# Graph network on one core: eight row buffers, schedule registers loaded ahead, the mean's factor in a matmul operand, a copy made by a transfer, an addition moved to POOL

## What was changed

The load of sorted edge rows in edge stage 1 uses eight buffers in place of four. The schedule's registers of DVE's edge loop are loaded four at a time during the loop, ahead of their use, and the wait for gathered rows stands at every fourth step in place of every eighth. In layers 2 and 3 the sums' factor -1/32 is in PE's operand (minus_mean in place of ident), and in layers 0 and 1 in the centring instruction, so the scaling instruction L1791/L1798 goes. In node stage 1 the copy of the sums into node_in[s][1] (L1821) is a transfer by SP, behind the load of the chunk's rows. In node stage 3 the addition of the plain rows (L1745) is made by POOL, and the order of DVE's parts in layers 2 and 3 is new.

```diff
+
+        def eights(eng, body):
+
+            for s, m in product(range(2), range(4)):
+                body(0, s, m)
+            with eng.Fori(1, NG // 8 - 1) as i:
+                for s, m in product(range(2), range(4)):
+                    body(i, s, m)
+            for s, m in product(range(2), range(4)):
+                body(NG // 8 - 1, s, m)
+            for m in range(NG % 8):
+                body(NG // 8, 0, m)
...
-        N_STEPS = 2
+        N_STEPS = 1
...
 
-            def load_by_dst(i, m):
-
+            def load_by_dst(i, s, m):
+                r, g = 4 * s + m, 8 * i + 4 * s + m
                 if not (isinstance(i, int) and i == 0):
-                    sp.wait_ge(with_attr, 4 * (i - 1) + m + 1)
-                n = len(quad_tiles(i, m))
-                sp.dma_start(edge_rows[m][:, 0:n, :].rearrange("p t w -> p (t w)"),
-                             by_dst.rearrange("(p t) w -> p (t w)", p=P)[:, ds((4 * i + m) * (G * RW), n * RW)]
-                             ).then_inc(by_dst_in[m], 16)
+                    sp.wait_ge(with_attr, g - 7)
+                n = G - UNUSED if octet_last(i, s, m) else G
+                sp.dma_start(edge_rows[r][:, 0:n, :].rearrange("p t w -> p (t w)"),
+                             by_dst.rearrange("(p t) w -> p (t w)", p=P)[:, ds(g * (G * RW), n * RW)]
+                             ).then_inc(by_dst_in[r], 16)
 
...
                                      table(xt[1], D)[:, ds(c * D, n * D)]).then_inc(n_in[s], 16)
+                        sp.dma_start(node_in[s][1].rearrange("p c w -> p (c w)")[:, 0:n * D],
+                                     xs_flat[:, ds(c * D, n * D)]).then_inc(h_in[s], 16)
                     elif l == 3:
                         wait(sp, n_added, added_at(l, i, s) - 1)
                         sp.dma_start(node_in[s][0].rearrange("p c w -> p (c w)")[:, 0:n * D],
...
             after_places(sp)
-            quads(sp, load_by_dst)
...
-                def add_attr(i, m):
-                    n = len(quad_tiles(i, m))
-                    pool.wait_ge(x_at[m], quad_moved(0, i + 1, m))
-                    nc.gpsimd.tensor_tensor(xg[m][:, 0:n, :], xg[m][:, 0:n, :], edge_rows[m][:, 0:n, 0:D],
+                def get_sorted(i, s, m):
+                    r, n = 4 * s + m, G - UNUSED if octet_last(i, s, m) else G
+                    pool.wait_ge(from_at, 8 * i + r + 1)
+                    pool.sem_inc(pool_turns, 1)
+                    for t in range(n):
+                        nc.gpsimd.indirect_dma_start(xg[m][:, t, :], None, xt[1],
+                                                     bass.IndirectOffsetOnAxis(at_four[r][:, t:t + 1], 0),
+                                                     bounds_check=bound[NT - 1], oob_is_err=True).then_inc(x_at[m], 16)
+
+                def add_attr(i, s, m):
+                    r, n = 4 * s + m, G - UNUSED if octet_last(i, s, m) else G
+                    pool.wait_ge(x_at[m], quad_moved(0, 2 * i + s + 1, m))
+                    nc.gpsimd.tensor_tensor(xg[m][:, 0:n, :], xg[m][:, 0:n, :], edge_rows[r][:, 0:n, 0:D],
                                             ALU.add).then_inc(with_attr, 1)
 
-                def body(i, m):
-                    if not (isinstance(i, int) and 4 * i + m < 2):
-                        get(i, m)
-                        if l == 1:
-                            add_attr(i - (m < 2), (m + 2) % 4)
+                def body_sorted(i, s, m):
+                    r = 4 * s + m
+                    if not (isinstance(i, int) and 8 * i + r < 2):
+                        get_sorted(i, s, m)
+                        r_old = (r + 6) % 8
+                        add_attr(i - (r < 2), r_old // 4, r_old % 4)
 
                 after_nodes(pool, l - 1)
-                get(0, 0)
-                get(0, 1)
-                quads(pool, body)
                 if l == 1:
-                    add_attr(QUADS, 0)
-                    add_attr(QUADS, 1)
+                    get_sorted(0, 0, 0)
+                    get_sorted(0, 0, 1)
+                    eights(pool, body_sorted)
+                    add_attr(NG // 8, 0, 0)
+                    add_attr(NG // 8, 0, 1)
+                else:
+                    quads(pool, get)
...
 
+                def add(i, s, n):
+
+                    pool.wait_ge(n_in[s], loaded(l, i, s))
+                    pool.wait_ge(n_scaled, scaled_at(l, i, s) + 1)
+                    pool.sem_inc(pool_turns, 1)
+                    nc.gpsimd.tensor_tensor(
+                        x_of(i, s, n), x_of(i, s, n),
+                        node_in[s][0].rearrange("p c w -> p (c w)")[:, 0:n * D].rearrange("p (c w) -> p c w", w=D),
+                        ALU.add).then_inc(n_added, 1)
+
                 def body(i, s, n):
-                    if l == 3 and behind(i, s):
-                        scale(*behind(i, s))
+                    if l == 3:
+                        if behind(i, s):
+                            scale(*behind(i, s))
+                        add(i, s, n)
                     if l < 3 and before(i, s):
                         finish(*before(i, s))
 
...
                 def stage(i, m):
-                    if l == 1:
-                        n = len(quad_tiles(i, m))
-                        cs = ds((4 * i + m) * G, n)
-                        act.wait_ge(by_dst_in[m], 16 * (i + 1))
-                        nc.scalar.activation(src_row[:, cs], edge_rows[m][:, 0:n, D], ACT.Relu)
-                        copy(keys[:, cs, 1:3], edge_rows[m][:, 0:n, D + 1:RW])
-                        nc.scalar.activation(at_four[m][:, 0:n], edge_rows[m][:, 0:n, D], ACT.Relu).then_inc(from_at, 1)
-                    else:
-                        copy(at_four[m][:, :], src_row[:, ds((4 * i + m) * G, G)]).then_inc(from_at, 1)
+                    copy(at_four[m][:, :], src_row[:, ds((4 * i + m) * G, G)]).then_inc(from_at, 1)
 
                 def body(i, m):
                     g = 4 * i + m
                     n = len(quad_tiles(i, m))
                     act.wait_ge(x_at[m], quad_moved(l - 1, i + 1, m))
-                    to = sent[:, ds(g * G, n), 0:D]
-                    if l == 1:
-                        act.wait_ge(with_attr, g + 1)
-                        nc.scalar.activation(to, xg[m][:, 0:n, :], ACT.Relu).then_inc(sent_at, 1)
-                    else:
-                        copy(to, xg[m][:, 0:n, :]).then_inc(sent_at, 1)
+                    copy(sent[:, ds(g * G, n), 0:D], xg[m][:, 0:n, :]).then_inc(sent_at, 1)
                     if not quad_last(i, m, 4):
                         stage(i + 1, m)
 
+                def stage_sorted(i, s, m):
+                    r, g = 4 * s + m, 8 * i + 4 * s + m
+                    n = G - UNUSED if octet_last(i, s, m) else G
+                    cs = ds(g * G, n)
+                    act.wait_ge(by_dst_in[r], 16 * (i + 1))
+                    nc.scalar.activation(at_four[r][:, 0:n], edge_rows[r][:, 0:n, D], ACT.Relu).then_inc(from_at, 1)
+                    nc.scalar.activation(src_row[:, cs], edge_rows[r][:, 0:n, D], ACT.Relu)
+                    copy(keys[:, cs, 1:3], edge_rows[r][:, 0:n, D + 1:RW])
+
+                def body_sorted(i, s, m):
+                    r, g = 4 * s + m, 8 * i + 4 * s + m
+                    n = G - UNUSED if octet_last(i, s, m) else G
+                    act.wait_ge(x_at[m], quad_moved(0, 2 * i + s + 1, m))
+                    act.wait_ge(with_attr, g + 1)
+                    nc.scalar.activation(sent[:, ds(g * G, n), 0:D], xg[m][:, 0:n, :],
+                                         ACT.Relu).then_inc(sent_at, 1)
+                    if not (isinstance(i, int) and g + 4 >= NG):
+                        stage_sorted(i + s, 1 - s, m)
+
                 after_nodes(act, l - 1)
                 for m in range(4):
-                    stage(0, m)
-                quads(act, body)
+                    if l == 1:
+                        stage_sorted(0, 0, m)
+                    else:
+                        stage(0, m)
+                if l == 1:
+                    eights(act, body_sorted)
+                else:
+                    quads(act, body)
 
             for l in (1, 2, 3):
                 edges(l)
...
             def mlp(i, s, n):
-                pe.wait_ge(m_h, 2 * i + s + 1)
+                pe.wait_ge(h_in[s], 16 * (i + 1))
                 for a, *rest in zip(*(steps_at(i, s, n, lag) for lag in range(4))):
                     turn(*a, s)
...
-                        last = nc.tensor.matmul(psum[:, 3 * s + m, 0:w * D], ident[:, :],
-                                                mean.unsqueeze(2).to_broadcast([P, w, D]), start=False, stop=True)
+                        sums = small[:, s, 5, m * (512 // D):m * (512 // D) + w]
+                        last = nc.tensor.matmul(psum[:, 3 * s + m, 0:w * D], minus_mean[:, :],
+                                                sums.unsqueeze(2).to_broadcast([P, w, D]), start=False, stop=True)
```

(142 more changed lines are left out.)

## The computation

```python
# layer 1: only the last of the five GINE layers reaches the output
msg = relu(x[src] + edge_attr); agg = segment_sum(msg, dst)
h = (1 + eps) * x + agg
x = layernorm(x + relu(relu(h @ W1.T + b1) @ W2.T + b2))
# layer 2
x = layernorm(x + segment_sum(x[src], dst) / max(deg, 1))
# layer 3
x = layernorm(x + segment_sum((x * cj)[src], dst) * ci)
```

## Baseline

| | before |
|---|---|
| median of 3 runs (lowest to highest) | 4460.71 us (4454.24 to 4465.26) |
| profiled execution, its span | 4457.44 us, 4455.4 us |
| busy PE, DVE, ACT, POOL | 2774.8, 3618.0, 985.5, 3204.5 us |
| edge stage 1: last work of POOL, of DVE | 2822.9, 2869.3 us from the start |
| node stage 1: from one copy L1821 to the next in the chain of waits (2978.95, 2989.92) | 10.97 us |
| edge stage 3: last gather issued, last addition of DVE | 4282.3, 4297.9 us |
| store of a chunk (768 KB), load of a chunk in layers 1 and 3, median to landing | 5.7, 5.1 us |

### Profiler output for the unedited kernel

The page is one execution under the profiler, slowest core; times in us unless marked ns, Lnnn a source line. Parts: engine busy times, 40 slices in busy tenths (PEclk is TensorE's granted clock), DMA queues, the critical chain, the costliest instruction groups (busy, mean ns, idle before and its releaser), DMA issues.

```text
span 4455.4 us, 58459 instructions
## 1 busy us (share of the span) xinstructions
PE 2774.8 (62%) x9670; PEld 1570.7 (35%) x9670; DVE 3618.0 (81%) x10238; ACT 985.5 (22%) x2529; POOL 3204.5 (72%) x2914
## 2 busy tenths in 40 slices
PE   5777777777777760000037777775777775777766
PEld 5555555445555440000013333452333332333322
DVE  6899999899899888662048888797888887888888
ACT  3223333233333222231001111263000022000002
POOL 6677777777777777777778888267777744777770
PEclk8755555555555555555567777897888888888888
DMA  8400000000000005332111111142000023000025
GB/s 261 137 13 13 13 13 13 12 13 13 13 13 13 13 13 164 123 124 56 26 22 24 24 24 24 28 135 79 12 12 12 12 89 149 12 12 12 12 64 172
DMA packets 194920, 221.21 MB, mean 50 GB/s; under 512 B 111661, under 2 KB 169916, under 8 KB 194874
## 3 DMA queue, kind: packets, MB, share of 16 engines
q1 hardware_dynamic: 55706, 167.50, 11.2%
q0 software_dynamic: 87584, 46.82, 6.7%
q10 hardware_dynamic: 51584, 6.41, 0.9%
HBM read 114.29 MB, written 106.23 MB: 49 GB/s over the span
## 4 chain that ended last, share of the span: by engine, by line
POOL 31%; issue 17%; DVE 7%; DMA 4%; ACT 1%; PE 1%; DVEq 1%; POOLq 0%; SPq 0%; ACTq 0%
POOL xg L789 20%; POOL by_dst L777 9%; DMA edge_rows<-by_dst 3%; DVE small L1807 1%; DVE small L1788 1%; POOL xg L796 1%; DMA x<-arena 1%; DVE xs L1745 1%; DVE arena L1821 0%; ACT arena L985 0%; DVE small L1816 0%; ACT at_four L1107 0%; DVE xs L1927 0%; DVE xs L1775 0%; ACT small L996 0%
## 5 line engine op out<-in xcount | busy, mean ns | idle before, releaser
L1286 PE MATMUL psum<-arena 128*128 128x256 f32 (+1 forms) x2928 | 1207.0, 540 | 1100.6 <-DVE arena L1916 1095.4
L789 POOL DMA_INDIRECT xg<-x,at_four x1173 | 1226.3, 1045 | 352.4 <-issue 317.6
L1286 PEld LDWEIGHTS psum<-arena 128*128 128x128 f32 x2928 | 562.9, 240 | 1746.2 <-DVE arena L1916 1744.0
L1914 DVE TENSOR_SCALAR arena<-row_no,keys 128x128 f32<-128x128 f32 x1464 | 418.1, 286 | 445.3 <-ACT arena L1118 235.8
L1916 DVE SCALAR_TENSOR_TENSOR arena<-attr,keys,arena 128x256 f32 (+1 forms) x1464 | 710.8, 486 | 3.3
L1927 DVE TENSOR_TENSOR xs<-xs,psum 128x256 f32 x1470 | 604.1, 411 | 1.7 <-DVE xs L1927 1.1
L777 POOL DMA_INDIRECT by_dst<-edge_rows,at_four x391 | 444.4, 1137 | 131.8 <-issue 118.6
L730 POOL DMA_INDIRECT xg<-in_x_dram,at_four x303 | 312.9, 1033 | 113.6 <-issue 91.2
L1210 PE MATMUL psum<-w_b,arena 32*128 32x160 f32 x784 | 342.3, 536 | 0.0
L1208 PE MATMUL psum<-w_a,arena 128*128 128x160 f32 x784 | 328.7, 521 | 1.2 <-ACT arena L924 1.2
L938 ACT ACTIVATE arena<-arena,one 128x512 bf16<-128x512 bf16 x392 | 250.7, 710 | 139.5 <-DVE arena L1540 139.5
(11 more groups left out here) (213 smaller groups left out, 4711.9 us busy)
## 6 DMA issues: line engine op xcount, KB each, us to landing
x<-arena SPq DMA_DIRECT2D x48, 768.0 KB, 5.7
xg<-x,at_four POOLq DMA_INDIRECT x1173, 2.4
state_even<-arena SPq DMA_DIRECT2D x16, 840.0 KB, 5.7
state_odd<-arena SPq DMA_DIRECT2D x16, 840.0 KB, 7.6
arena<-state_even SPq DMA_DIRECT2D x16, 840.0 KB, 4.4
arena<-state_odd SPq DMA_DIRECT2D x16, 840.0 KB, 7.1
arena<-x SPq DMA_DIRECT2D x16, 768.0 KB, 5.1
x_plain<-arena SPq DMA_DIRECT2D x16, 768.0 KB, 3.2
```

Of the source, the lines that this page charges most:

```text
L789: nc.gpsimd.indirect_dma_start(xg[m][:, t, :], None, xt[l], bass.IndirectOffsetOnAxis(at_four[m][:, t:t + 1], 0), bounds_check=bound[NT - ...
L1286: nc.tensor.matmul(bank(b, HB * w), picked[b], spread_flat[b][:, 0:HB * w], start=True, stop=True).then_inc(step_out, 1)
L1914: v.tensor_scalar(picked[b], row_no[:, :], keys[:, ds(t, 1), 1], None, ALU.is_equal)
```

## Expected

POOL and DVE were taken to bound the edge stages, with DVE ending edge stage 1 and fullest in node stage 2. Terms -36 -12 -17 -19 +50 gave -34 us, 4427 us; range 4388 to 4470.

## On the chip

Change in run time: +1.6%.

The changed kernel took 4534.90 us (median of 4 runs, 4530.33 to 4544.43) against 4462.99 us of the kernel before on the same chip: ratio 1.0164, 95% interval 1.0138 to 1.0191. It is slower by 72 us; 34 us faster had been forecast.

The account below looks back on a forecast made before the run.

Parts of the forecast that it names:

- Node stage 1 loses, +50 us: Node stage 1: transfer, three PE steps and an addition make a chunk about 14.2 us, +3.2 us on 15.5 chunks.
- strongest way to end slower: Node stage 1: PE's clock falls, transfer 10 us, chunk 18 us, stage +109 us, kernel 4486 us; slower overall given 0.13.
- DVE loses a 3 us copy of each chunk in that stage: Node stage 1: a 3 us copy leaves DVE's 10.97 us chunk, but it was made two chunks ahead.
- Registers ahead free 36 us in edge stage 1: Edge stage 1: without 1.17 us of schedule reading per eight steps, DVE ends some 10 us behind POOL, not 46: -36 us.
- the eight buffers are worth little: Edge stages: eight row buffers bring little, since POOL hardly waits; no size of their own given.
- The other stages, -48 us together: Edge stages 2 and 3 about -6 us each, node stage 2 -17 us, node stage 3 -19 us.

## Afterwards

### Why the prediction was wrong

The forecast was 34 us faster; the kernel became 72 us slower, outside the range. **The main cause is the release of the new transfer in node stage 1.** The sums were copied by DVE two chunks ahead; the transfer that replaced the copy waits for the last addition of the chunk two before, and PE, which works in order, needs it before it can finish the chunk between. Each chunk became 20 us long in place of 11, and the stage went from 200.4 to 328.9 us. With DVE's copy put back alone, the stage took 200.2 us and the kernel 1.2% less than before; with the same transfer kept but released when PE had turned the old tile, 201.5 us.

1. *Node stage 1 loses, +50 us: right in direction, too small.* The prediction had this loop and put it at 14.2 us a chunk: the transfer at 7 us, three PE steps at 2.2 us each, and an addition. The transfer was as forecast (0.6 us to issue, 6.4 us to land). Two terms were wrong. The PE steps took 8.1 us and not 6.6 up to the point where ACT turns to its square: PE began them, after some 9 us without work, at a granted clock of 0.50, the lower of its two levels (1.2 GHz; the first step took 4.1 us, the second 2.4). And the loop was not closed: the last addition stands behind the variance in DVE's order, and the variance behind ACT's square, which the same PE steps lead up to. With the addition put ahead of the variance and nothing else, the period fell to 16.3 us and the stage to 286.4 us. That order is 42 us of the stage. Of the other 36 us of the miss PE's longer steps are some 25, by an estimate (8.2 us in a period of that run against 6.6, on 15.5 chunks); no run took them away alone. The prediction's strongest way to end slower, 4486 us, had PE's clock falling, which it did, and a transfer of 10 us, where 6.4 us were measured; it had no square and no variance in the loop either, and the kernel took 49 us more than that.

2. *DVE loses a 3 us copy of each chunk in that stage: by itself worth nothing.* DVE was busy 87 us of 90 there, so the copy looks like time to be won, and the prediction names nothing else that bounds the stage before. The chain of waits of the kernel before shows in part of the chunks a second loop of the same length, with no DVE copy in it:

```profile
2961.55 0.56 DVE xs L1775
...
2962.28 0.34 SPq L633
...
2962.95 6.50 DMA x<-arena
...
2969.48 1.49 ACT arena L985
...
2971.16 1.50 issue
2972.66 0.56 DVE xs L1775
```

That is 11.1 us from one last addition to the next: SP's load and store in order, the store of 6.5 us, the square, the variance. Without the copy (the transfer released early) but with this loop the stage stayed at 201.5 us; with the copy, but with the last addition put ahead of the variance and so out of the loop, it stayed at 199.5 us; with neither copy nor loop it fell to 176.5 us. The prediction used the 6.5 us store as a measure for a transfer and did not ask what waited for it. "Perfetto Trace Analysis" of the Trainium skill, section DMA Optimizations, says that, above all where there are loops, it may make sense to issue inputs from one engine and outputs from another; the store behind a waiting load in this chain is such a case, and no run here tried the split.

3. *Registers ahead free 36 us in edge stage 1: 3.3 us.* The prediction took the 1.17 us gap in each eight steps for time that goes when the loads move. In 510 us of the stage (2290 to 2800 us) the kernel before made 424 steps and the one after 423, and DVE ended 44 us behind POOL's last work (46 before) and not 10. Groups by line, before and then after (busy, mean ns, idle before):

```profile
L1916 DVE SCALAR_TENSOR_TENSOR arena<-attr,keys,arena 128x264 f32 x424 | 212.6, 501 | 1.7
...
L1914 DVE TENSOR_SCALAR arena<-row_no,keys 128x128 f32<-128x128 f32 x424 | 121.4, 286 | 62.9 <-issue 40.8 <-ACT arena L1118 22.0
```

```profile
L1961 DVE SCALAR_TENSOR_TENSOR arena<-attr,keys,arena 128x264 f32 x422 | 215.5, 511 | 1.6
...
L1959 DVE TENSOR_SCALAR arena<-row_no,keys 128x128 f32<-128x128 f32 x423 | 128.5, 304 | 46.9 <-issue 33.7 <-ACT arena L1164 12.3
```

The idle time fell from 62.9 to 46.9 us, and the two spreads took 10 us more. The register loads are in DVE's own instruction stream (DVEq): before, one of 849 ns at the head of each eight steps; after, one of 343 ns behind the sixth step and one at the loop's end (ns min/median/max).

```profile
L1899 DVEq TENSOR_LOAD <-hat x186: 349/849/1110, 2066.9 to 4295.9; - x186
```

```profile
L1943 DVEq TENSOR_LOAD <-hat x375: 339/343/606, 2067.2 to 4400.3; - x188
```

Loading ahead did not take the gap away. Of the 46.9 us, 37.6 still stand at the head of the eight steps (0.71 us each time on average, 1.19 before), and 9.3 inside them, where there was no idle time before. One such head (start us, us):

```profile
2710.87 0.42 DVE L1959 TENSOR_SCALAR arena<-row_no,keys 128x128 f32<-128x128 f32 x1 [0.78 <-issue]
```

The load at that loop's end starts at 2709.6 and takes 342 ns, so this gap lies behind it, where DVEq has the loop's branch and other work on registers. The prediction put the whole gap down to reading the schedule; what of it would go without any load was not tried.

With the old loop and DVE's copy put back and the eight buffers kept, the idle time was 62.9 us and the spread 286 ns again, so the loop and not the buffers does it; why the spreads lengthen was not tried. "DMA: Bandwidth & Descriptors" of the Trainium skill, section Latency and other measured facts, puts the floor of a `tensor_load` at about 600 ns; the loads of four values here (TENSOR_LOAD above) took 343 ns, and the measurement decides. That the eight buffers are worth little held: with them and the old loop the stage took 611.9 us (612.2 before), and POOL made 353 gathers in those 510 us before and after.

4. *The other stages, -48 us together: -44 us.* Edge stages 2 and 3 gave 11.7 us (12 forecast), but as 10.6 and 1.1 and not 6 and 6, so that the sum was met by luck; some 5 us of it are at the start of stage 2, where DVE waited 6.1 us for its first rows and not 11.5. With the old loop put back (and DVE's copy), edge stage 2 took 8.2 us more than with the new loop and the copy. Node stage 3 gave 23.3 us of 19; for the first 73 us of it POOL made its two passes a chunk without a pause, 6.1 us a chunk. Node stage 2 gave 9.4 us of 17. There ACT's square, whose tile the store reads, waited 39.5 us for the store where it had waited 10.8, before and then after:

```profile
L985 ACT ACTIVATE arena<-psum 128x1536 f32<-128x1536 f32 (+1 forms) x17 | 23.8, 1397 | 39.6 <-PE psum L1348 28.8 <-DMA x<-arena 10.8
```

```profile
L1024 ACT ACTIVATE arena<-psum 128x1536 f32<-128x1536 f32 (+1 forms) x17 | 23.8, 1398 | 60.5 <-DMA x<-arena 39.5 <-PE psum L1399 21.0
```

DVE's variance waited 16.5 us for the square where it had waited 3.0. By an estimate from these sums over the stage, the 22.1 us of scaling that went (L1791, 17 chunks) less those 13.5 us leave 8.6 us, near the 9.4 measured; no run took this wait away.

The sum of the misses, 78.5 us in node stage 1 and 32.7 in edge stage 1, is the distance to the forecast (from -34 to +81 us between the profiled runs) but for 4 us of the others.

### What to carry to other kernels

When work moves from a compute engine to a transfer, compare the release first: what the old instruction waited for, what the new one waits for, and who stands in order behind it. Follow the loop until it closes, from an event to the same event of the next chunk, through every in-order queue. And before counting the work taken off a busy engine as time, look in the chain for a second loop of the same length: here two bounds on each other gave nothing until both were gone.

### What was not expected of the hardware

After some 9 us without work PE ran the first of its three steps at half the pace: two matmuls of 128x384 took 1.28 us of the chain where they take 0.65 later in the same chunk, at a granted clock of 0.50 and 1.00. The prediction had this as a risk and not in its sum. The register loads of DVE's queue took 343 ns for four values and 849 ns for twelve. And three movements of 768 KB in 9 us ran at 262 GB/s with the DMA engines 76% busy, and no transfer stood in that stage's chain of waits.
